# Plain waits, fewer signals and paced gathers in the edge phase of a graph transformer

## The diff under test

Ten `hold` places of the edge phase become plain waits (GpSimd's stay). The two distance rows of one block, and the two weighed products of one block, raise their semaphore once instead of twice, and what waits for them counts so. In the first sixteen blocks of a layer GpSimd waits, from the seventh block on, until VectorE has multiplied the scores of the block six before.

```diff
+LEAD = 6
 # SyncE, edges
-                    hold(sp, S["evac"], k * G + ((q + 1) * QB + layer * NB), S["sp_passed"])
+                    sp.wait_ge(S["evac"], k * G + ((q + 1) * QB + layer * NB))
-                        hold(sp, S["near"], k * (2 * G) + (layer * NB + G) * 2, S["sp_passed"])
+                        sp.wait_ge(S["near"], k * G + (layer * NB + G))
 # GpSimd, gathers
+                        if begin and par * G + i >= LEAD:
+                            pool.wait_ge(S["q_used"], layer * NB + par * G + i - LEAD + 1)
 # TensorE, ahead and the first three blocks
-                        hold(pe, S["q_used"], n + 1, S["pe_passed"])
+                        pe.wait_ge(S["q_used"], n + 1)
-                    hold(pe, S["hot_q"], b0 + x + 1, S["pe_passed"])
+                    pe.wait_ge(S["hot_q"], b0 + x + 1)
 # ScalarE: node_near, node_hot, place, evacuate
-                        hold(act, S["q_ready"], n - 3, S["act_passed"])
+                        act.wait_ge(S["q_ready"], n - 3)
-                        hold(act, S[f"pos_in{par}"], turn * 16 + (layer * (NGRP // 2) + 1) * 16, S["act_passed"])
+                        act.wait_ge(S[f"pos_in{par}"], turn * 16 + (layer * (NGRP // 2) + 1) * 16)
                     for a in range(2):
-                        sca.activation(hot_q[...], pos_b[...], ACT.Abs, bias=row_of[:, a:a + 1]).then_inc(S["near"], 1)
+                        near = sca.activation(hot_q[...], pos_b[...], ACT.Abs, bias=row_of[:, a:a + 1])
+                    near.then_inc(S["near"], 1)
-                    act.wait_ge(S["near"], n * 2 + 2)
+                    act.wait_ge(S["near"], n + 1)
-                        hold(act, S["agg"], n - 3, S["act_passed"])
+                        act.wait_ge(S["agg"], n - 3)
-                        hold(act, S[f"agg_out{q}"], k * 16 + stored(q, layer), S["act_passed"])
+                        act.wait_ge(S[f"agg_out{q}"], k * 16 + stored(q, layer))
 # VectorE: weigh, halve
-                    tt(val[:, 0:2], val[:, 0:2], w[:, 0:2]..., ALU.mult).then_inc(S["weighed"], 1)
+                    tt(val[:, 0:2], val[:, 0:2], w[:, 0:2]..., ALU.mult)
                     ...
                     tt(two, val[:, 2:4], w[:, 2:4]..., ALU.mult).then_inc(S["weighed"], 1)
-                    v.wait_ge(S["weighed"], n * 2 + 2)
+                    v.wait_ge(S["weighed"], n + 1)
```

More of the change, by code:

```diff
@@ L1243, in node_near @@
                     if not fresh:
-                        hold(act, S["q_ready"], n - 3, S["act_passed"])
+                        act.wait_ge(S["q_ready"], n - 3)
                     if i == 0:
-                        hold(act, S[f"pos_in{par}"], turn * 16 + (layer * (NGRP // 2) + 1) * 16, S["act_passed"])
+                        act.wait_ge(S[f"pos_in{par}"], turn * 16 + (layer * (NGRP // 2) + 1) * 16)
                     for a in range(2):
-                        sca.activation(hot_q[:, i % 4, a * P:(a + 1) * P], pos_b[:, par, i * P:(i + 1) * P], ACT.Abs, bias=row_of[:, a:a + 1]).then_inc(S["near"], 1)
+                        near = sca.activation(hot_q[:, i % 4, a * P:(a + 1) * P], pos_b[:, par, i * P:(i + 1) * P], ACT.Abs, bias=row_of[:, a:a + 1])
+                    near.then_inc(S["near"], 1)
                 def node_hot(i, n):
-                    act.wait_ge(S["near"], n * 2 + 2)
+                    act.wait_ge(S["near"], n + 1)
                     sca.activation(hot_q[:, i % 4, :], hot_q[:, i % 4, :], ACT.Relu, bias=ones[:, 0:1], scale=-1.0).then_inc(S["hot_q"], 1)
@@ L1953, in weigh @@
                     w = w_of[:, i].rearrange("p j (a h) -> p j a h", a=1)
-                    tt(val[:, 0:2], val[:, 0:2], w[:, 0:2].to_broadcast([P, 2, DH, H]), ALU.mult).then_inc(S["weighed"], 1)
+                    tt(val[:, 0:2], val[:, 0:2], w[:, 0:2].to_broadcast([P, 2, DH, H]), ALU.mult)
                     if not fresh:
```

## The computation

```python
x = x + gnn(layernorm(x), edges, ...)
def gnn(...):                       # N=3125, E=100000, D=256, H=8 heads of 32
    h = x @ w_in + b_in
    for l in range(2):
        xn = layernorm(h)
        q, k, v = xn @ wq[l], xn @ wk[l], xn @ wv[l]       # with biases
        scores = einsum('ehd,ehd->eh', q[dst], k[src]) * scale
        ex = exp(scores - segment_max(scores, dst)[dst])
        attn = ex / segment_sum(ex, dst)[dst]
        agg = segment_sum(attn * v[src], dst)
        h = h + agg @ wo[l]
        h = h + gelu(layernorm(h) @ w1[l]) @ w2[l]
    return h
x = x + moe(layernorm(x))           # top 2 of 8 experts, the same for all tokens
```

## Where the time went without the edit

| | us |
|---|---|
| median of three runs (range) | 3872.09 (3860.8 to 3874.86) |
| the profiled execution: time / span | 3861.7 / 3859.9 |
| VectorE busy | 2485.9 (64%) |
| TensorE matmul busy | 2259.6 (59%) |
| GpSimd busy | 1842.0 (48%) |
| ScalarE busy | 1328.6 (34%) |

### Its profile

The page is one execution under the profiler, slowest core; times in us unless marked ns, Lnnn a source line. Parts: engine busy times, 40 slices in busy tenths (PEclk is TensorE's granted clock), DMA queues, the critical chain, the costliest instruction groups (busy, mean ns, idle before and its releaser), DMA issues. The chain is left out here.

```text
span 3859.9 us, 35539 instructions
## 1 busy us (share of the span) xinstructions
PE 2259.6 (59%) x7207; PEld 1532.8 (40%) x7208; DVE 2485.9 (64%) x3966; ACT 1328.6 (34%) x3895; POOL 1842.0 (48%) x1938
## 2 busy tenths in 40 slices
PE   5634555455555555488854555555545555587897
PEld 3422333333333333366632333333333333365676
DVE  5766777777677777534435776876777777544333
ACT  1223444444443444122213443443444434222231
POOL 4055666666666665111036666666666666121000
PEclk8866766766676676699975666676667667689899
DMA  3365766666667666321246666666666667322101
GB/s 104 110 178 166 209 208 207 208 205 215 196 207 216 201 208 192 96 68 60 81 130 181 206 208 209 205 208 209 203 208 206 202 211 214 90 60 62 47 31 34
DMA packets 246235, 623.21 MB, mean 161 GB/s; under 512 B 46779, under 2 KB 102259, under 8 KB 246074
## 3 DMA queue, kind: packets, MB, share of 16 engines
q0 software_dynamic: 149904, 471.38, 41.1%
q1 hardware_dynamic: 96170, 150.25, 11.9%
HBM read 526.62 MB, written 94.78 MB: 161 GB/s over the span
## 5 line engine op out<-in xcount | busy, mean ns | idle before, releaser
L774 POOL DMA_INDIRECT ring<-kv_table,stage_ix x1760 | 1679.7, 954 | 1005.0 <-issue 554.0
L1020 PE MATMUL bank<-qs,hot_q 128*128 x1760 | 717.1, 556 | 706.1 <-issue 424.4
L1033 PE MATMUL bank<-ring,hot_w 128*128 128x272 f32 x1760 | 689.2, 530 | 501.7 <-issue 306.1
L1940 DVE TENSOR_TENSOR ring<-ring,bank 128x1024 f32<-128x1024 f32 x440 | 532.3, 1210 | 548.4 <-issue 359.1
L1020 PEld LDWEIGHTS bank<-qs,hot_q 128*128 128x128 f32 x1760 | 464.5, 276 | 886.7 <-issue 790.3
L1033 PEld LDWEIGHTS bank<-ring,hot_w 128*128 128x128 f32 x1760 | 412.7, 254 | 757.5 <-issue 497.5
L1945 DVE TENSOR_REDUCE s<-ring 128x32 f32<-128x1024 f32 x440 | 532.6, 1210 | 4.2
L1274 ACT ACTIVATE stage_o<-bank 128x272 f32<-128x272 f32 x440 | 167.5, 385 | 525.0 <-remote 318.3
L1258 ACT ACTIVATE s<-bank 128x8 f32<-128x8 f32 x440 | 78.1, 178 | 736.5 <-remote 434.8
L1248 ACT ACTIVATE hot_q<-pos_b,row_of 128x128 f32<-128x128 bf16 x880 | 303.8, 394 | 12.6 <-DMA pos_b<-rel_d 8.9
L1957 DVE TENSOR_TENSOR bank<-ring,bank 128x512 f32<-128x512 f32 x440 | 300.6, 683 | 0.0
(11 more groups left out here) (326 smaller groups left out, 2155.7 us busy)
## 6 DMA issues: line engine op xcount, KB each, us to landing
agg_d<-stage_o SPq DMA_DIRECT2D x108, 544.0 KB
ring<-kv_table,stage_ix POOLq DMA_INDIRECT x1760
pos_b<-rel_d SPq DMA_DIRECT2D x54, 256.0 KB
kv_table<-ring SPq DMA_DIRECT2D x50, 250.0 KB
h_dram<-ring SPq DMA_DIRECT2D x15, 625.0 KB
ring<-h_dram SPq DMA_DIRECT2D x15, 625.0 KB
ring<-in_x_dram SPq DMA_DIRECT2D x10, 625.0 KB
ring<-kv_table SPq DMA_DIRECT2D x10, 625.0 KB
```

The source lines that it names most:

```text
L774: gps.indirect_dma_start(out=chunk[:, par * G + i, j, :], out_offset=None, in_=table, in_offset=bass.IndirectOffsetOnAxis(ap=stage_ix[:, p ...
L1020: mm = ten.matmul(q_bank(third, i)[:, 0:QC], hot_q[:, i % 4, a * P:(a + 1) * P], qs[:, bass.ds(t * QC + a * QC, QC)], start=(a == 0), stop ...
L1033: mm = ten.matmul(b_acc[i % 2][:, lo - OWN:MC], hot_w[:, i % 4, :], chunk[:, s, j, lo:ROW], start=(j == 0), stop=(j == QD // 2 - 1), skip_ ...
L1940: tt(k_, k_, q, ALU.mult).then_inc(S["q_used"], 1)
```

## Measured

The kernel needs nearly the same time, 0.3% less.

The changed kernel takes 3855.53 us (median of 11 runs, 3846.93 to 3866.29), beside 3867.83 us of the kernel before (11 runs, 3858.17 to 3874.86). The ratio is 0.997, with a 95% interval of 0.9957 to 0.9983: faster by 12 us, within half a per cent. The two profiled executions took 3861.45 and 3861.7 us, so the pair of traces doesn't show the 12 us; it shows what stayed. The diff turns eight `hold` places into plain waits, not ten; three of them come up once per block. The program executes 33,972 instructions in place of 35,539.

The account below looks back on a forecast made before the run. The prediction saw no engine full in the edge phases and took late signals as the cost. Fewer increments were to save about 95 us, discounted a little, with a few us per layer for pacing: 3795 us, between 3650 and 3895.

Parts of the forecast that it names:

- That no engine was full and that late signals cost GpSimd its time: Edge phases, 2300 to 3000 us: VectorE busy 517.52 of 700 us; GpSimd loses 87.9 us to waits ended by remote events.
- That TensorE's results are what is late: Edge phase: query matmuls end at 2509.2, ScalarE copies at 2517.35; sums end at 2512.5, GpSimd goes on at 2523.78.
- The step that failed: Edge phases: delays shrink with increments, 18 to 13 per block, saving 24 us per 700, about 95 us over 2,750 us.
- That the removed instructions themselves save next to nothing: Edge phase: removing instructions saves next to nothing by itself, since ScalarE and TensorE have idle time.
- The pacing: Each layer's start: GpSimd's wait for VectorE should hardly bind, costing a few us for each layer.
- That VectorE scores seven or eight blocks from 2000 to 2050 us: GpSimd builds ten blocks while VectorE scores seven or eight, so the lead stays under six until the first maxima.
- The way to the other side: Delays come from untouched gather traffic or instruction loading, and pacing adds one per layer start: 3910 us; slower over 0.5%: 0.18.
- The added 40 us: At each layer's start the pacing makes GpSimd sit through one delay: 20 us twice, giving 3910 us.

## Review

### Why the prediction was right about the place and wrong about the remedy and its size

- **Main cause of the outcome.** In the edge phase TensorE's completions arrive late while GpSimd builds four gathers per block, mostly without a break; this doesn't depend on how many signals the engines raise, and the change leaves the gathers as they are. Below, the delay is the time from the recorded end of a block's query or sum matmuls to ScalarE's copy of their result; a late copy is one before which ScalarE stood idle for over 1.5 us past that end. Shown by: the mean delay was 6.13 us before and 6.08 us after. With two gathers per block in place of four the kernel took 3288.19 us, with a mean delay of 1.71 us and, from 600 to 1400 and from 2300 to 3000 us, no late copy in place of 104; all 11 late copies of that kernel lie in or right behind the stretches at each layer's start in which it still builds four per block. With gathers of half the bytes it took 3862.07 us, with 5.91 us; with half the query matmuls 3823.45 us, with 5.72 us.
- **That no engine was full and that late signals cost GpSimd its time** was read rightly. From 2300 to 3000 us GpSimd lost 87.9 us to waits ended by a remote event before and 80.9 us after, and it built 474 gathers in both.
- **That TensorE's results are what is late** was right too. The reading was even too mild: the copy at 2517.35 us, which it compared with queries that ended at 2509.2, reads, in the order of the program, the group before, which ended at 2504.29. GpSimd's gather at 2523.78 us likewise needs sums that ended at 2507.45 and not at 2512.5.
- **The step that failed** is the premise that the delays shrink with the semaphore increments: 5 of 18 per block were to give back 5/18 of GpSimd's 87.9 us, about 95 us over the edge phases. The plain waits and single signals alone, without the paced gathers, gave 3 us (3864.56 us, a gain of 0 to 0.25%), and the delay stayed. With 13 increments more per block the time rose by 40 us over the changed kernel, to 3895.90 us, with a mean delay of 5.93 us: some 3 us for each, 15 us for five. So the term was missized by a factor of six or more, because it was tied to the wrong thing.
- **That the removed instructions themselves save next to nothing** is borne out as far as the runs tell, by the same 0 to 0.25%.
- **The pacing** was said to bind hardly, a few us for each layer. It bound once in each layer, for 10.22 and 7.98 us. That VectorE scores seven or eight blocks from 2000 to 2050 us was a little too many, the trace of before has six; the lead passed six in the wait for the first maxima, in which VectorE starved for 28.23 us in the changed kernel's second layer. But these waits stand in place of stops of 19.93 and 10.14 us that GpSimd made two blocks later in the kernel before, so they cost nothing. Without the pacing the kernel took 3864.56 us, in place of 3855.53 us: the pacing may have brought most of the 12 us, where the prediction gave it a small cost, but the intervals overlap and this stays open.
- **The way to the other side** named the gathers' own traffic as a source that the change doesn't touch. The source was right in part (their number, not their bytes). The added 40 us didn't come, as the paced waits replaced longer ones.
- The time lay inside the range of 3650 to 3895 us, but near its upper end. From the 3872.09 us known then, 77 us (2.0%) were forecast; 12 us (0.3%) came, so that the time fell inside the range says little for the mechanism.

### What to carry to other kernels

When a wait ends long after the record of the instruction that should end it, find out what the delay depends on before pricing a remedy as a share of it. One run with half the suspected cause did that here: half the gathers took the late copies from 104 to none in the same stretches, while half the gathers' bytes left 94 and half the query matmuls 88. A moment that looks like the release can mislead: 57 of the 104 late copies came in a stop of GpSimd, some 2.4 us after it began, but 47 came while it built on, and making GpSimd stop by VectorE's scores in every block left the mean delay at 6.01 us and took 3942.96 us. Counters and single signals are worth their own few nanoseconds (3 us over 440 blocks is 7 ns each), not a share of the waits around them. An engine that issues DMAs in unbroken sequence can set the pace through others' late completions while its own busy share is 64% in that stretch. Fewer gathers gained 558 us here (GpSimd's own work was halved with them, and half the edges left out), fewer bytes nothing; whether fewer, larger gathers of all the edges keep such a gain wasn't run.

### What was not expected of the hardware

While gathers were issued every 1.25 us, TensorE's completions reached ScalarE so late that its copies began up to 28.1 us behind the recorded end, with up to 10.7 us of that spent idle. Halving the gathers' bytes took the DMA engines from 0.68 to 0.39 busy and moved neither the delay (6.08 and 5.91 us) nor the time. Three things stay open: whether it is the gathers' issue or their completions that hold TensorE up, since both were halved together; whether the matmuls or only their signals are late; and why the delays don't begin with the gathers. In the second layer of the kernel before, the first gather is built at 1986.11 us, the copies up to 2012.51 us come within 0.4 us of the recorded end, and the first late one is at 2023.01.
